# A graph network's attention stage on one core: batch border reordered, edge weights read from PSUM

**Trace summary.** One profiled execution on the slowest core, in us unless ns is written; L12 is line 12 of the kernel. 1 busy time (PEld: TensorE's weight loads), 2 busy tenths in 40 slices (PEclk: granted clock), 3 DMA queues, 4 the chain that ended last, 5 costly groups with the idle time before them and its releaser, 6 DMA issues. The chain is left out here.

```text
span 4530.9 us, 80362 instructions
## 1 busy us (share of the span) xinstructions
PE 3546.9 (78%) x15394; PEld 2484.9 (55%) x16105; DVE 2120.5 (47%) x6178; ACT 503.5 (11%) x1176; POOL 3118.4 (69%) x3154
## 2 busy tenths in 40 slices
PE   4888888887888888887888888882676776767687
PEld 2556556564555555554666666661454554545534
DVE  4333333334333333333455555552676767766733
ACT  2000000000000000000011010110111111111112
POOL 4777777776777777776777777765777777777000
PEclk9999999999999999998999999996787887878889
DMA  6333333334333333333444444445545545454211
GB/s 205 105 115 114 115 105 115 114 105 113 114 105 114 115 105 114 114 109 105 127 133 129 131 132 128 133 121 134 151 134 150 139 137 150 136 147 125 96 66 57
DMA packets 279473, 549.58 MB, mean 121 GB/s; under 512 B 103262, under 2 KB 172710, under 8 KB 275502
## 3 DMA queue, kind: packets, MB, share of 16 engines
q0 software_dynamic: 150528, 414.45, 32.5%
q10 hardware_dynamic: 65998, 75.34, 5.1%
q1 hardware_dynamic: 62848, 58.74, 4.2%
HBM read 490.73 MB, written 56.75 MB: 121 GB/s over the span
## 5 line engine op out<-in xcount | busy, mean ns | idle before, releaser
L582 POOL DMA_INDIRECT arena<-h_table,idx_v x2352 | 2240.4, 953 | 800.6 <-issue 714.6
L689 PE MATMUL banks<-arena 128*128 x5856 | 1461.6, 394 | 294.6 <-SPq L604 266.8
L689 PEld LDWEIGHTS banks<-arena 128*128 128x128 f32 x5856 | 1105.3, 194 | 616.3 <-issue 431.6
L641 DVE TENSOR_SCALAR arena<-iota_t,dst_e 128x128 f32<-128x128 f32 x2928 | 846.4, 306 | 850.2 <-PE banks L689 569.0
L1005 POOL DMA_INDIRECT arena<-vs_table,idx_v x784 | 874.7, 1116 | 284.9 <-issue 280.9
L1205 PE MATMUL banks<-arena 128*128 x1952 | 519.6, 418 | 86.5 <-DVE arena L1507 85.9
L692 PE MATMUL banks<-zeros 128*128 128x512 bf16 x1730 | 503.3, 386 | 39.9 <-issue 3.7
L1205 PEld LDWEIGHTS banks<-arena 128*128 128x128 f32 x1952 | 366.2, 198 | 236.5 <-issue 164.5
L692 PEld LDWEIGHTS banks<-zeros 128*128 128x128 bf16 x2440 | 243.2, 100 | 233.2 <-issue 16.9
L739 DVE TENSOR_SCALAR small<-banks 128x1 f32<-128x1 f32 x147 | 23.3, 158 | 734.9 <-PE banks L693 734.9
L793 ACT ACTIVATE lhs<-banks 128x512 f32<-128x512 f32 x147 | 87.8, 597 | 2360.6 <-PE banks L703 1654.2
(11 more groups left out here) (239 smaller groups left out, 2453.8 us busy)
## 6 DMA issues: line engine op xcount, KB each, us to landing
arena<-h_table,idx_v POOLq DMA_INDIRECT x2352
arena<-dst_dram SPq DMA_DIRECT2D x14, 1792.0 KB
arena<-vs_table,idx_v POOLq DMA_INDIRECT x784
h_table<-arena ACTq DMA_DIRECT2D x12, 1024.0 KB
tiles<-hln_dram ACTq DMA_DIRECT2D x64, 128.0 KB
hc_dram<-lhs ACTq DMA_DIRECT2D x64, 128.0 KB
tiles<-vs_table ACTq DMA_DIRECT2D x63, 128.0 KB
vs_table<-arena ACTq DMA_DIRECT2D x49, 132.0 KB
```

Source lines behind the costliest of these rows:

```text
L582: pool.indirect_dma_start(ring[:, s * BJ + j, 0:width], None, table, bass.IndirectOffsetOnAxis(idx_v[:, half, n * BJ + j:n * BJ + j + 1], ...
L641: dve.tensor_scalar(onehot[:, j, :], iota_t[:], dst_e[:, bass.ds(b * BJ + j, 1)], None, ALU.is_equal).then_inc(W["onehot_made"], 1)
L689: pe.matmul(agg[:, 0:D + 1], onehot[:, j, :], ring[:, (b % SLOTS) * BJ + j, 0:D + 1], start=False, stop=False).then_inc(W["onehot_used"], 1)
```

**Starting point.**

| what | before |
| --- | --- |
| time, median of 3 runs | 4532.12 us (4528.37 to 4533.06) |
| the profiled execution: time, span | 4532.74 us, 4530.9 us |
| granted TensorE clock over the span | 0.923 of full speed |
| indirect gathers of the attention stage (L1005) | 784, 1116 ns each, 874.7 us busy, 284.9 us idle before them |
| multiplications by the weights (L1497) | 196, 1224 ns each |
| `carry_over`, its first wait (L1457) | 13 times, first at 3265.7 us, last at 4238.0 us |

**Task.**

```python
s = jnp.einsum('nhc,nhc->nh', Qh, Kh) / jnp.sqrt(jnp.float32(HEAD_DIM))     # 8 heads
src, dst = edges plus one loop per node
alpha = jax.nn.leaky_relu(s[src] + s[dst], NEG_SLOPE)
m = jax.ops.segment_max(alpha, dst, num_segments=N)
e = jnp.exp(alpha - m[dst])
denom = jax.ops.segment_sum(e, dst, num_segments=N)
msg = Vh[src] * (e / denom[dst])[:, :, None]
attn = jax.ops.segment_sum(msg, dst, num_segments=N).reshape(N, D_MODEL)
h = x + attn @ Wo + bo
...
h = batch_norm(h); h = batch_norm(h + (relu(h @ W1 + b1) @ W2 + b2))
```

**Modification.** The order of work at a batch's border, and around each unit, is moved. `turn` and `products` go from the end of a unit on TensorE to its start, ahead of the waits for the batch's own weights and for the carried sums; the output's pipeline is thus one unit longer, and ScalarE takes the turned rows and the products before it takes the unit's sums, and loads the next unit's `h_self` behind them. ScalarE spreads the run marks behind the score rows instead of at the batch's start. VectorE makes the second part of the next batch's one-hot matrices at the start of `softmax`, loads the tile range there, and multiplies the first block's rows before `carry_over` instead of behind it. `weighted` reads the weights in PSUM (`back_w`) instead of the copy in SBUF. A small table `out_tile`, made once during the graph layers, holds for each unit which tile leaves the pipeline.

```diff
@@ -964,12 +969,12 @@
 
         def unit(eng, k, t):
 
-            packed = eng.value_load(unit_table[0:1, bass.ds(t + k * NT, 1)], min_val=0, max_val=65536 * NT - 1)
-            return within(eng, packed % 256, k * BB, k * BB + BB - 1), within(eng, packed // 256 % 256, k * BB, k * BB + BB - 1), packed
-
-        def two_back(eng, packed):
-
-            return within(eng, packed // 65536, 0, NT - 1)
+            both = eng.value_load(unit_table[0:1, bass.ds(t + k * NT, 1)], min_val=0, max_val=65535)
+            return within(eng, both % 256, k * BB, k * BB + BB - 1), within(eng, both // 256, k * BB, k * BB + BB - 1)
+
+        def tile_out(eng, u):
+
+            return eng.value_load(out_tile[0:1, bass.ds(u, 1)], min_val=0, max_val=NT - 1)
 
         def scores_of(c):
 
@@ -987,7 +992,7 @@
         def stored_through(sp, t):
 
             both = sp.value_load(tile_span[0:1, t:t + 1], min_val=0, max_val=NB * NB - 1)
-            return (both // (NB * BB) + (t + 4)) * 16
+            return (both // (NB * BB) + (t + 5)) * 16
 
 
         def attend_gpsimd(pool):
@@ -1186,14 +1191,16 @@
 
             def weigh(k):
                 t0, t1 = tiles_of_batch(pe, k)
-                pe.wait_ge(G["own_placed"], k + 1)
                 if k + 1 < KS:
                     pe.wait_ge(G["dst_taken"], len(CHUNKS) * (k + 2))
-                if k > 0:
-                    pe.wait_ge(G["carry_made"], k)
                 with pe.Fori(t0, t1 + 1) as t:
                     u = t + k
-                    b0, b1, _ = unit(pe, k, t)
+                    b0, b1 = unit(pe, k, t)
+                    turn(u)
+                    products(u)
+                    pe.wait_ge(G["own_placed"], k + 1)
+                    if k > 0:
+                        pe.wait_ge(G["carry_made"], k)
                     pe.wait_ge(G["carry_zero"], u + 1)
                     apart(pe)
                     pe.matmul(agg[:, 0:RW], ident[:], carry, start=True, stop=False)
@@ -1205,8 +1212,6 @@
                             pe.matmul(agg[:, 0:RW], onehot_v[:, j, :], v_ring[:, (b - (k - k % 2) * BB) * BJ + j, :],
                                       start=False, stop=False).then_inc(G["a_used"], 1)
                     pe.matmul(agg[:, 0:RW], zeros[:, 0:P], zeros[:, 0:RW], start=False, stop=True).then_inc(G["agg_done"], 1)
-                    turn(u)
-                    products(u)
                 return t1
 
             pe.wait_ge(late_in, 16)
@@ -1216,10 +1221,11 @@
             for k in range(KS):
                 softmax(k, t_before)
                 t_before = weigh(k)
-            turn(UNITS)
-            products(UNITS)
-            pe.wait_ge(G["lhs_made"], UNITS + 2)
-            products(UNITS + 1)
+            for u in (UNITS, UNITS + 1):
+                turn(u)
+                products(u)
+            pe.wait_ge(G["lhs_made"], UNITS + 3)
+            products(UNITS + 2)
 
 
         def attend_scalar(act):
...
@@ -1242,11 +1248,6 @@
                                    scores_of(c).rearrange("p g m s h -> p (g m) (s h)"), ACT.Copy).then_inc(G["dst_taken"], 1)
 
             def softmax(k):
-                if k > 0:
-                    act.wait_ge(G["runs_made"], k)
-                for i in range(2):
-                    act.activation(marks[:, i, :, 1:BB + 1], run_marks[0:1, i:i + 1, k * BB:(k + 1) * BB].broadcast_to([1, HEADS, BB]), ACT.Copy
-                                   ).then_inc(G["marks_spread"], 1)
                 for half in range(2):
                     act.wait_ge(landed_v[k % 2 * 2 + half], ROUND_DMAS * (k // 2 + 1))
                     blocks = slice(half * SLOTS, (half + 1) * SLOTS)
@@ -1258,6 +1259,11 @@
                                turned_s.rearrange("q (j p) -> q p j", j=BJ), ACT.Copy).then_inc(G["rows_in"], 1)
                 act.wait_ge(G["dots_made"], k + 1)
                 act.activation(o_row, dots, ACT.Copy, scale=2 * SLOPE).then_inc(G["own_low"], 1)
+                if k > 0:
+                    act.wait_ge(G["runs_made"], k)
+                for i in range(2):
+                    act.activation(marks[:, i, :, 1:BB + 1], run_marks[0:1, i:i + 1, k * BB:(k + 1) * BB].broadcast_to([1, HEADS, BB]), ACT.Copy
+                                   ).then_inc(G["marks_spread"], 1)
                 if k + 1 < KS:
                     take_scores(k + 1)
                 act.wait_ge(G["edge_arg"], k + 1)
@@ -1274,7 +1280,7 @@
@@ -1296,29 +1302,25 @@
                 t0, t1 = tiles_of_batch(act, k)
                 with act.Fori(t0, t1 + 1) as t:
                     u = t + k
-                    _, _, packed = unit(act, k, t)
-                    t2 = two_back(act, packed)
-                    own_load(u, t2)
-                    act.wait_ge(G["attn_made"], u + 1)
+                    take_turned(u)
+                    take_out(u, tile_out(act, u))
+                    own_load(u, tile_out(act, u + 1))
+                    act.wait_ge(G["attn_made"], u + 2)
                     act.dma_start(x_tile.rearrange("p (o d) -> p o d", o=1), v_rows[:, bass.ds(t, 1), 0:D]).then_inc(G["v_in"], 16)
                     act.wait_ge(G["agg_done"], u + 1)
                     apart(act)
                     act.activation(sums, agg[:, 0:RW], ACT.Copy).then_inc(G["agg_taken"], 1)
                     act.activation(carry, zeros[:, 0:RW], ACT.Copy).then_inc(G["carry_zero"], 1)
-                    take_turned(u)
-                    take_out(u, t2)
 
             take_scores(0)
             for k in range(KS):
                 softmax(k)
                 weigh(k)
-            packed = act.value_load(unit_table[0:1, KS * NT + NT - 1:(KS + 1) * NT], min_val=0, max_val=65536 * NT - 1)
-            t2 = two_back(act, packed)
-            own_load(UNITS, t2)
-            take_turned(UNITS)
-            take_out(UNITS, t2)
-            own_load(UNITS + 1, NT - 1)
-            take_out(UNITS + 1, NT - 1)
+            for u in (UNITS, UNITS + 1):
+                take_turned(u)
+                take_out(u, tile_out(act, u))
+                own_load(u, tile_out(act, u + 1))
+            take_out(UNITS + 2, NT - 1)
 
 
         SPLIT_DONE = 12
@@ -1392,11 +1394,13 @@
 
             def softmax(k):
                 more = k + 1 < KS
+                tiles = tiles_of_batch(dve, k)
                 keep = keep_row[k % 2]
                 fwd, bwd = keep[:, 0:BE], keep[:, 1:BE + 1]
                 back = slice(None, None, -1)
                 if more:
                     dst_onehots(k + 1, 0)
+                    dst_onehots(k + 1, 1)
                 dve.wait_ge(keep_in[k % 2], (k // 2 + 1) * 16)
                 dve.wait_ge(G["rows_in"], k + 1)
                 if k > 0:
@@ -1407,8 +1411,6 @@
                 dve.sem_inc(G["ends_made"], 1)
                 dve.wait_ge(G["own_low"], k + 1)
                 link(dve.tensor_tensor(a_row, s_row, dots, ALU.add))
-                if more:
-                    dst_onehots(k + 1, 1)
 
                 dve.wait_ge(G["ends_turned"], k + 1)
                 for i in range(2):
@@ -1449,10 +1451,10 @@
                     dve.wait_ge(G["rho_exp"], k)
                     link(dve.tensor_scalar(rho_diag, ident[0:HEADS, 0:HEADS], rho, None, ALU.mult))
                     dve.sem_inc(G["rho_ready"], 1)
-
-            def carry_over(k):
-
-                t0, _ = tiles_of_batch(dve, k)
+                return tiles
+
+            def carry_over(k, t0):
+
                 dve.wait_ge(G["rho_spread"], k)
                 dve.wait_ge(G["carry_zero"], t0 + (k + 1))
                 apart(dve)
@@ -1487,19 +1489,20 @@
                 dve.wait_ge(step, u * STEPS + 4)
                 dve.tensor_tensor(x_tile[:], x_tile[:], sums[:, 0:D], ALU.add).then_inc(step, 1)
                 dve.wait_ge(step, u * STEPS + 6)
-                dve.wait_ge(G["turned"], u + 1)
+                dve.wait_ge(G["turned"], u + 2)
                 apart(dve)
                 dve.tensor_tensor(heads(mean[:]), heads(x_tile[:]), spread(den), ALU.mult).then_inc(G["attn_made"], 1)
 
-            def weighted(b, slot):
+            def weighted(b, slot, s):
                 v = v_ring[:, bass.ds(slot * BJ, BJ), 0:D].rearrange("p j (h c) -> p j h c", h=HEADS)
-                w = v_ring[:, bass.ds(slot * BJ, BJ), D:VS].rearrange("p j (h o) -> p j h o", o=1)
+                w = back_w[:, :, bass.ds(s * HEADS, HEADS)].rearrange("p j (h o) -> p j h o", o=1)
                 dve.tensor_tensor(v, v, w.broadcast_to([P, BJ, HEADS, C]), ALU.mult).then_inc(G["rows_ready"], 1)
 
-            def weigh(k):
+            def weigh(k, t0, t1):
                 dve.wait_ge(G["edge_placed"], k + 1)
-                weighted(k * BB, k % 2 * BB)
-                t0, t1 = tiles_of_batch(dve, k)
+                weighted(k * BB, k % 2 * BB, 0)
+                if k > 0:
+                    carry_over(k, t0)
 
                 def src_onehots(t, b):
                     for j in range(0, BJ, 2):
@@ -1508,7 +1511,7 @@
 
```

(33 more changed lines are left out.)

**Forecast.** The prediction took the chain (81.0 us a batch) and the gathers (82.8 us) as abreast, so both must shorten. About 4.5 us at 13 borders, 58 us, off 4532 gives 4474, plus 2: 4476 us, range 4452 to 4508.

**Effect.** The kernel now needs 1.7% less time.

The changed kernel took 4451.84 us (median of 8 runs, 4449.94 to 4456.75) against 4529.54 us for the kernel before beside it (4524.32 to 4534.77): ratio 0.9829, 95% interval 0.9819 to 0.9840, 77.7 us less. The prediction was 4476 us, 4452 to 4508: the measured median lies at the low end of that range, 0.2 us under it.

A forecast was written before the change was run, and what follows sets the result against it.

The forecast's parts named there:

- Both limits must fall: Attention stage: chain and gathers run almost abreast, so both must shorten; PSUM weights take about 5.6 us off a batch's gathers.
- 82.8 us for a batch of gathers: Attention stage: 56 gathers a batch, hardly ever waiting, take 82.8 us, their start included, beside the chain's 81.0 us.
- The border's start: Last matmul to next batch's score copy, 3.9 us: only the sums' copy and clearing stay, saving about 2.4 us a border.
- VectorE's moves: Batch border: second one-hot compare, 0.89 us, leaves the path; first multiplication, 1.23 us, moves into VectorE's 2.14 us wait for TensorE.
- 2 us aside: Borders where TensorE's early products end later than the carried sums: 2 us added to the forecast time.
- A gap at every unit: Rival: 62 units each stand about 1.2 us longer for bounds, gathers stay blocked, about 4591 us; chance of slower 0.04.
- The sum: Whole kernel: about 4.5 us at each of 13 borders, 58 us off 4532, plus 2 us, gives 4476 us.

**Why the prediction was right in its way and short in its size.**

**Main cause.** The attention stage had two limits 1 us a batch apart: the chain of a batch's edge weights (softmax) and weighted sums (weigh), which run strictly one after the other (81.1 us a batch), and GpSimd's gathers (about 80). The change lowered both, to 75.3 and 72.8 us, and the time fell by 77.7 us. Neither half does it alone: the new order with the weights still read in SBUF took 4508.9 us (20.9 less than before), the weights in PSUM on the old order 4525.9 us (3.9 less, within the noise). The two alone add up to 24.8 us; the other 53 us come only together, and they are there in the trace as waits: with the new order and weights in SBUF, ScalarE stood 53.2 us for gathered rows behind the stage's start, with both 1.5 us.

**Both limits must fall: right.** The prediction said that the chain and the gathers run abreast and that PSUM weights free the gathers enough for the chain's gain to be kept. A gather that began during a multiplication with both inputs in SBUF took 1.46 us on average (181 of them), during one with its weights in PSUM 0.95 us (171); the mean of all 784 went from 1116 to 992 ns, 56 x 0.124 = 6.9 us a batch, where 5.6 was predicted. The prediction's 82.8 us for a batch of gathers took in the 46.3 us of idle time ahead of the first one; without it they had about 80, a little less than the chain, which is why the chain set the pace before.

The Trainium skill, SBUF — State Buffer, section "Who interferes with whom", says: "A DVE instruction with two SBUF inputs contends with a GpSimd instruction that reads SBUF"; the second input comes through the read interface that both share. The trace agrees as far as it goes: 1.46 and 0.95 us above, with the one input moved to PSUM.

**The border's start: mis-sized.** By the border's start we mean the stretch from a batch's last matmul to the first scan of the next batch on VectorE. The prediction took 2.4 us off each of 13 borders there, 31 us; the traces show 56.9 us. It was read from one border, a plain one (6.5 us before, 3.2 after). At five of the 13 borders the last unit holds one block alone, and there the old order paid more, 8.9 to 11.8 us (4.5 to 5.0 after). The first border fell from 12.8 to 5.2 us; with the weights in PSUM alone it took 6.1, so that most of this is the gathers' doing. One of the five, before:

```profile
3645.98 0.28 PE L1207 MATMUL banks<-zeros 128*128 128x272 bf16 x1
...
3646.96 0.36 ACTq L1278 DMA_DIRECT2D tiles<-hln_dram  x1
...
3650.77 0.68 PE L1183 MATMUL banks<-lhs,arena 128*128 128x128 f32 x4 [4.29 <-DMA tiles<-hln_dram]
...
3655.16 0.65 ACT L1253 ACTIVATE arena<-arena 128x224 f32<-128x224 f32 x2
```

The unit's own rows (L1278) were asked for only after ScalarE had stored the unit before, 1.0 us behind the short unit's last matmul (L1207), and the products (L1183), on which the score copy (L1253) hung, stood 4.29 us for them. The copy came 9.2 us behind that matmul. With `turn` and `products` at the unit's start the products and their wait no longer lie there, and at this border the copy comes 2.3 us behind. With both back at the unit's end, and the load at its old place, but all else changed, the kernel took 4502.4 us, 50.6 us more than the changed kernel. These moves were the bulk of the chain's gain.

**VectorE's moves: mis-sized the other way.** The second one-hot compare, taken out of the path, and the first multiplication, moved ahead of the carried sums, were put at 0.89 + 1.23 = 2.1 us a border, 28 us; with the two put back in the changed kernel it took 4462.0 us, 10.2 us more. The sizes were right where TensorE had nothing else to do: with `turn` and `products` left at the unit's end, the span from a batch's first scan to its first weighted matmul fell from 24.3 to 22.2 us. In the changed kernel it fell only to about 23.1, since TensorE's early products now end after VectorE is ready:

```profile
3704.48 0.66 PE L1178 MATMUL banks<-ident,tiles 128*128 128x128 f32 x2 [0.64 <-issue]
...
3704.54 0.17 DVE L1462 TENSOR_TENSOR arena<-arena,banks 128x16 f32<-128x16 f32 x1
...
3706.78 0.76 DVE L1510 TENSOR_TENSOR arena<-iota_t,dst_e 128x256 f32<-128x256 f32 x2 [0.34 <-DVE iota_t L1517]
...
3707.07 0.64 PE L1189 MATMUL banks<-ident,tiles 128*128 128x128 f32 x2
...
3707.50 0.85 PE L1206 MATMUL banks<-arena,ident 128*128 128x272 f32 x2
```

The carried sums (L1462) are there at 3704.71 us and the first pair of one-hot matrices about 3707.2; the last product ends at 3707.71 and the carried sums enter (L1206) only around then. The prediction had set 2 us aside in all for this; the sum over the 13 spans is 287.6 us with `turn` and `products` at the unit's end and 299.8 us in the changed kernel, 12.2 us. The windows of the trace (from:to and length in us; busy us and number of the products' matmuls in L1188, then of their weight loads; then the granted clock, the DMA share and GB/s) show the products at two clocks:

```profile
3704.40:3707.50 3.10, 2.12 (x8) 1.90 (x8) 0.50 0.56 129
3713.60:3715.60 2.00, 1.29 (x8) 1.05 (x8) 1.00 0.55 140
```

The same eight matmuls took 2.12 us at the border, at half the clock (1.2 GHz), after a softmax in which TensorE was mostly idle (busy 4.6 of the 12 us from 3690 to 3702), and 1.29 us in a later unit at full clock (2.4 GHz).

**A gap at every unit: there, but small.** The rival was that TensorE would stand about 1.2 us at each of 62 units for the unit's bounds, 74 us in all. From a unit's last matmul to the next unit's first weighted one it took 2.14 us before and 2.8 after on average, for instance (before, then after):

```profile
3642.01 0.28 PE L1207 MATMUL banks<-zeros 128*128 128x272 bf16 x1
...
3644.15 2.00 PE L1205 MATMUL banks<-arena 128*128 x8
```

```profile
3603.71 0.28 PE L1214 MATMUL banks<-zeros 128*128 128x272 bf16 x1
...
3604.30 0.41 PE L1178 MATMUL banks<-ident,tiles 128*128 128x128 f32 x2 [0.31 <-issue]
...
3606.51 1.99 PE L1212 MATMUL banks<-arena 128*128 x8
```

Most of it is swallowed where TensorE waits for VectorE's one-hot matrices in any case, at the later blocks of a unit (waits of the stage: us in total, times, longest; before, then after):

```profile
PE banks L1205 <- DVE arena L1507: 85.9, 105, 1.4
```

```profile
PE banks L1212 <- DVE arena L1510: 44.9, 97, 1.9
```

What is left is 8.5 us: the 45 units that are not the first of their batch took 529.9 us before and 538.4 after. The weighted matmuls all the same fell from 634.9 to 628.3 us, since the first units of the batches fell from 105.1 to 90.0. A batch's first eight weighted matmuls took 3.84 us on average before, 3.80 with `turn` and `products` back at the unit's end, and 2.32 in the changed kernel. Two windows show the clock in them (columns as above, L1205 before, then L1212 after):

```profile
3759.68:3763.40 3.72, 3.72 (x8) 2.49 (x8) 0.50 0.54 118
```

```profile
3708.18:3710.17 1.99, 1.99 (x8) 1.33 (x7) 1.00 0.58 138
```

In the changed kernel the products run in the slow stretch, and the clock is up, at least in part, when the weighted matmuls begin. So what the early products cost ahead of the weighted matmuls, 12.2 us, comes back in them; the prediction had 2 us of the cost and nothing of what comes back.

**The sum: near, partly by luck.** The prediction took 58 us off and gave 2 back; 77.7 us came off. It had 31 us for the border's start (56.9 measured) and 28 us for VectorE's moves (the span that they shorten fell by 12.5), and nothing for the weighted matmuls (6.6). The first two errors go opposite ways, so that the sum came nearer than its parts.

**What to carry to other kernels.**

Where two engines run abreast, price a change to one by the distance to the other: the new order was worth 74 us with the gathers freed (4525.9 to 4451.8) and 21 without. Here GpSimd's gathers were freed by moving one input of VectorE's multiplication into PSUM, at no cost to VectorE (1224 and 1221 ns), but alone it was worth 3.9 us, within the noise: it pays once the chain is the shorter of the two. And look at several borders before multiplying one: here five of thirteen were a third longer or more than a plain one, for a load that was issued late in a short unit.

**What the runs showed of the hardware that was not expected.**

A scan on VectorE with both inputs in SBUF holds a gather up as the multiplication did (timeline of the changed kernel; the scan's two inputs are rows in SBUF, and `banks` is its starting value):

```profile
3693.52 1.29 DVE L1432 TENSOR_TENSOR_SCAN arena<-arena,banks 112x512 f32<-112x512 bf16 x1
...
3693.65 1.91 POOL L1010 DMA_INDIRECT arena<-vs_table,idx_v  x1 [0.30 <-issue]
```

The gather began 0.13 us into the scan and ended 0.75 us behind it, 1.91 us instead of 0.95. When a gather begins decides: of the 13 that began in this scan, the seven that began 0.13 to 0.16 us into it took 1.89 to 1.91 us, and the four that began 1.03 us into it or later 0.95 to 1.01. In the kernel before, 12 of 13 began 0.96 us into the same scan or later and took 0.97 to 1.08. So a mean over many was needed to price it.

VectorE's one-hot compares, with one large input, hold gathers up too: before, the 21 that began during one took 1.16 to 1.52 us, such as this one, which began 0.22 us into a compare of 0.89 us:

```profile
3739.02 1.48 POOL L1005 DMA_INDIRECT arena<-vs_table,idx_v  x1 [0.30 <-issue]
```

That it is the gather's read of its indices which waits was not tried.
